# Order of VectorE's steps at the end of a delta rule and the start of a soft mixture; a second norm applied by ScalarE

### What is the reference?

```python
# block 3: gated delta rule, over 256 tokens of each sequence
def step(S, inp):
    q_t, k_t, v_t, a_t, b_t = inp
    ...
    Sk = jnp.einsum('bij,bj->bi', S, k_t)
    S = a * (S - b * (Sk[:, :, None] * k_t[:, None, :])) + b * (v_t[:, :, None] * k_t[:, None, :])
    o = jnp.einsum('bi,bij->bj', q_t, S)
    return (S, o)
...
o = o.swapaxes(0, 1) * gate
return o @ Wo.T + bo

# block 4: soft mixture, 16 experts x 64 slots
x = _layernorm(x, norm_g, norm_b)
se = _layernorm(slot_embeds, slot_g, slot_b) * scale
logits = jnp.einsum('bnd,esd->bnes', x, se)
dispatch = jax.nn.softmax(logits, axis=1)
combine = jax.nn.softmax(logits.reshape(x.shape[0], x.shape[1], -1), axis=-1)
slots = jnp.einsum('bnd,bnes->besd', x, dispatch)
gate = jax.nn.gelu(jnp.einsum('besd,edf->besf', slots, Wg) + bg[None, :, None, :], approximate=False)
up = jnp.einsum('besd,edf->besf', slots, Wu) + bu[None, :, None, :]
eout = jnp.einsum('besf,efo->beso', gate * up, Wd) + bd[None, :, None, :]
...
return jnp.einsum('bns,bso->bno', combine, eout)
```

### Which lines change?

The first inverse of G is turned behind the third inversion of F. In G's last levels the fifth level's inversion comes ahead of the first norm's statistics, which are cut in two calls. VectorE takes the slot maxima of unit 0 behind G's outputs of the states, and its token maxima behind G's second scores; TensorE turns the maxima behind the second scores. The second norm's variance moves ahead of unit 1's maxima, its inverse root on GpSimd ahead of the split of unit 1's maxima, and it is applied by ScalarE (behind unit 0's combine weights) where VectorE did it in unit 1. The rows of unit 0 are copied ahead of G's addition. TensorE computes the second slot logits of unit 1 ahead of its token logits.

```diff
--- before.py
+++ after.py
@@ -1705,8 +1705,8 @@
                 norm.inverse_root(pool, nc, 0, exponent)
                 split_maxima(0)
                 scale_tokens(0)
+                norm.inverse_root(pool, nc, 1, exponent)
                 split_maxima(1)
-                norm.inverse_root(pool, nc, 1, exponent)
                 for u in range(UNITS):
                     if u == TURN:
                         split_turned()
@@ -1979,8 +1979,8 @@
                 slot_logits(0, 1)
                 second_values(G)
                 token_logits(0)
+                second_scores(G)
                 turn_maxima(0)
-                second_scores(G)
                 outputs(G)
                 shift_tokens(0)
                 project_out(G)
@@ -1988,8 +1988,8 @@
                 spread_sums(0)
                 shift_slots(0)
                 slot_logits(1, 0)
+                slot_logits(1, 1)
                 token_logits(1)
-                slot_logits(1, 1)
                 slots(0)
                 for u in range(1, UNITS):
                     shift_tokens(u)
@@ -2172,6 +2172,8 @@
                         for j in range(2):
                             slot_sums(u + 1, j)
                     combined(u)
+                    if u == 0:
+                        norm.shift(act, nc, X, XN, 1).then_inc(s["xn1"], 1)
                 act.wait_ge(s["en0"], 1)
                 nc.scalar.activation(en[:, :], en[:, :], ACT.Exp).then_inc(s["en"], 1)
 
@@ -2360,9 +2362,9 @@
                 start.weigh_decays(dve)
                 start.lower(dve)
                 start.first_inverse_turned(dve, v)
-                start.first_inverse(dve)
                 invert(F, 2)
                 turn_inverse(F, 2)
+                start.first_inverse(dve)
                 values(F)
                 level_down(F, 3)
                 level_down(G, 0)
@@ -2387,36 +2389,35 @@
                 outputs(F)
                 level_down(G, 4)
                 add_out(F, 0)
+                level_up(G, 4)
                 dve.wait_ge(F.s["xadd"], 1)
-                norm.variance(dve, nc, X, 0, -1)
-                level_up(G, 4)
+                norm.statistics(nc, X, 0)
                 level_down(G, 5)
+                norm.variance_of_statistics(dve, nc, 0, -1)
                 level_up(G, 5)
                 weigh_first_values(G)
                 split_first(0)
                 split_first(1)
                 first_scores(G)
-                slot_max(0)
                 second_values(G)
                 states_outputs(G)
+                slot_max(0)
+                second_scores(G)
                 token_max(0)
-                second_scores(G)
                 copy_max_rows(0)
                 outputs(G)
                 split_shift(0)
+                copy_rows(0)
                 add_out(G, 1)
+                dve.wait_ge(G.s["xadd"], 1)
+                norm.variance(dve, nc, X, 1, -1)
                 for u in range(UNITS):
                     if u:
                         copy_slots(u - 1)
-                    copy_rows(u)
-                    if u == 1:
-                        norm.shift_on_vector(dve, nc, X, XN, 1).then_inc(s["xn1"], 1)
+                        copy_rows(u)
                     if u + 1 < UNITS:
                         slot_max(u + 1)
                         token_max(u + 1)
-                        if u == 0:
-                            dve.wait_ge(G.s["xadd"], 1)
-                            norm.variance(dve, nc, X, 1, -1)
                         copy_max_rows(u + 1)
                         split_shift(u + 1)
                     if u == TURN:
```

### What did one profiled run look like?

The page is one execution under the profiler, slowest core; times in us unless marked ns, Lnnn a source line. Parts: engine busy times, 40 slices in busy tenths (PEclk is TensorE's granted clock), DMA queues, the critical chain, the costliest instruction groups (busy, mean ns, idle before and its releaser), DMA issues.

```text
span 381.3 us, 6088 instructions; the slowest of 8 cores (377.3 to 381.3 us)
## 1 busy us (share of the span) xinstructions
PE 351.6 (92%) x2067; PEld 277.7 (73%) x2067; DVE 261.9 (69%) x625; ACT 223.8 (59%) x458; POOL 183.5 (48%) x219
## 2 busy tenths in 40 slices
PE   6899899999999999999999889978789998999983
PEld 2534377676877778787878779867567775999982
DVE  5675789999777636486776776536686875745555
ACT  3888978576889667787452730123457775544310
POOL 2003455577868667696770262213047575635300
PEclk9999999999999999999999999969999998999997
DMA  6783382000000000000000795000300000000001
GB/s 154 178 223 84 74 247 77 0 1 2 1 1 2 0 0 3 1 0 2 0 0 2 212 295 158 0 3 0 113 0 3 0 2 0 3 2 0 2 2 55
DMA packets 18942, 18.07 MB, mean 47 GB/s; under 512 B 2720, under 2 KB 15360, under 8 KB 18784
## 3 DMA queue, kind: packets, MB, share of 16 engines
q1 hardware_dynamic: 18768, 17.62, 16.9%
q10 hardware_dynamic: 144, 0.07, 0.1%
HBM read 17.15 MB, written 0.52 MB: 46 GB/s over the span
## 4 chain that ended last, share of the span: by engine, by line
PE 62%; DVE 17%; issue 4%; ACT 4%; POOL 2%; POOLq 0%; DVEq 0%; ACTq 0%
PE bank L132 7%; PE bank L134 7%; PE bank L133 7%; PE bank L2028 4%; PE bank L2044 4%; PE bank L1924 3%; PE bank L1737 3%; DVE m_hs L1356 2%; PE bank L1044 2%; PE bank L1046 2%; PE bank L1045 2%; PE bank L1845 2%; PE bank L1847 2%; PE bank L1846 2%; PE bank L1748 1%
## 5 line engine op out<-in xcount | busy, mean ns | idle before, releaser
L1221 POOL TENSOR_TENSOR m_hT_low<-m_hs,m_hT_high 128x512 fp32r<-128x512 f32 x63 | 85.3, 1358 | 41.8 <-ACT m_hT_high L1148 41.7
L1356 DVE TENSOR_TENSOR m_hs<-m_hs,bank 128x512 f32<-128x512 f32 x64 | 43.5, 682 | 34.8 <-ACT m_hs L1142 23.1
L1148 ACT CAST m_hT_high<-m_hs 128x512 fp32r<-128x512 f32 x64 | 39.6, 618 | 15.9 <-DVE m_hs L1356 15.9
L1142 ACT ACTIVATE m_hs<-bank 128x512 f32<-128x512 f32 x64 | 38.3, 599 | 11.1 <-PE bank L134 10.9
L2191 ACT ACTIVATE second_work<-bank,kept_bg 128x256 f32<-128x256 f32 x32 | 13.4, 470 | 27.2 <-PE bank L134 27.2
L2462 DVE SCALAR_TENSOR_TENSOR second_work<-bank,kept_bu,second_work 128x256 f32<-128x256 f32 x32 | 14.0, 480 | 18.9 <-ACT second_work L2191 18.8
L1044 PE MATMUL bank<-m_hT_high,down_high 128*128 128x512 f32 x60 | 23.9, 399 | 0.2 <-DVE stage L1364 0.2
L1045 PE MATMUL bank<-m_hT_low,down_high 128*128 128x512 f32 x60 | 23.6, 393 | 0.0
L1046 PE MATMUL bank<-m_hT_high,down_low 128*128 128x512 f32 x60 | 23.6, 393 | 0.0
L2110 ACT ACTIVATE first_work<-bank,l_shift 128x256 f32<-128x256 f32 x32 | 14.8, 477 | 5.7 <-DVE l_shift L2300 5.7
L2028 PE MATMUL bank<-wd,second_work 128*128 128x128 f32 x128 | 17.0, 275 | 1.1 <-DVE second_work L2476 1.1
(11 more groups left out here) (560 smaller groups left out, 1099.4 us busy)
## 6 DMA issues: line engine op xcount, KB each, us to landing
stage<-in_w_gate_dram SPq DMA_DIRECT2D x8, 256.0 KB, 5.5
stage<-in_w_up_dram SPq DMA_DIRECT2D x8, 256.0 KB, 5.7
stage<-in_w_down_dram SPq DMA_DIRECT2D x8, 256.0 KB, 8.0
wg<-in_Wg_dram SPq DMA_DIRECT2D x1, 2048.0 KB, 12.6
wu<-in_Wu_dram SPq DMA_DIRECT2D x1, 2048.0 KB, 20.4
second_work<-in_bd_dram SPq DMA_DIRECT2D x1, 1024.0 KB, 4.9
const<-in_const_dram SPq DMA_DIRECT2D x1, 704.0 KB, 7.1
se<-in_slots_dram SPq DMA_DIRECT2D x1, 512.0 KB, 9.0
```

The costliest lines, as they stand in the source:

```text
L1142: nc.scalar.activation(hs[m % DEPTH][:, :], gate_bank[m % 2][:, :], ACT.Silu).then_inc(s["silu"], 1)
L1148: nc.scalar.copy(hT[m % DEPTH][0][:, :], hu[m % DEPTH]).then_inc(s["hh"], 1)
L1221: nc.gpsimd.tensor_tensor(hT[m % DEPTH][1][:, :], hu[m % DEPTH], hT[m % DEPTH][0][:, :].bitcast(F32), ALU.subtract).then_inc(s["h"], 1)
L1356: v.tensor_tensor(hu[m % DEPTH], hs[m % DEPTH][:, :], up_bank[m % 2][:, :], ALU.mult).then_inc(s["hu"], 1)
```

### How fast was the old version?

| | |
|---|---|
| median of 3 executions | 381.27 us (380.35 to 382.9) |
| the profiled execution | 383.05 us |
| its span, slowest core (core 2) | 381.3 us; the cores from 377.3 to 381.3 |
| mean granted TensorE clock, cores 0 to 7 | 0.997, 0.991, 0.981, 0.998, 0.997, 0.988, 0.994, 0.990 |
| busy share | PE 92%, DVE 69%, ACT 59%, POOL 48% |

### Faster or slower?

The edit saved 1.3% of the run time.

The changed kernel takes 377.01 us (median of 4 executions, 375.46 to 378.95), against 382.07 us for the kernel before (4 executions, 380.35 to 382.9): a ratio of 0.987, with a 95% interval of 0.984 to 0.990. It is faster by 1.3%, 5.1 us between the medians. 377.01 lies inside the range forecast, 0.3 us from the 376.7 named. In most executions of the experiments further on, one or both dies stood at a lower clock ahead of the delta rule (a mean of 0.92 in the cores touched), so their slowest cores' times, medians of 392 to 394 us, with 396 to 397 us for the kernel before timed beside them, don't compare with 377.

A forecast was written before the change was run, and what follows sets the result against it. The bounding chain of waits changes hands between TensorE and VectorE, then TensorE alone from unit 2 on. Terms of 0.6 + 0.2 + 2.0 + 1.5 = 4.3 us gave 377.0 us; a spared clock loss made it 376.7, range 374.3 to 379.3 us.

The forecast's parts named there:

- The inversion ahead of the first norm's statistics: Delta rule, G's last levels: the fifth inversion, no longer behind the first norm's statistics, starts 0.6 us sooner.
- the moved transpose: Delta rule: turning G's first inverse behind F's third inversion brings about 0.2 us, an estimate.
- The maxima of unit 0 behind two short steps: Around G's second values: they come 1.3 us sooner, but the second scores wait for ScalarE's copy; nothing counted.
- The danger named with it: Ahead of G's second scores: TensorE, idle over 1 us, gets half the clock for 10 us; end near 383.0 us.
- The variance out of the path ahead of unit 1's token shift: Mixture, VectorE: second norm's variance falls into a gap; with earlier rows and slot logits, unit 1's shift comes 2.0 us sooner.
- The norm applied by ScalarE: Mixture, unit 1's shift to the next: without VectorE's 2.37 us application, 7.55 us falls to 6.0, a gain of 1.5 us.
- From unit 2 on TensorE alone bounds the time: Mixture from unit 2 on: TensorE alone sets the pace, one unit in 6.01 us.
- The clock, of which shorter waits of TensorE might spare a part: Slowest core, 248 to 257 us, clock at 0.6: shorter TensorE waits may spare part of the loss, 0.3 us forecast.

### Why was the prediction right?

**The main cause.** The kernel became faster mainly because VectorE's work for the second norm left the path of the mixture's units 1 and 2, together with an order that gives VectorE the slot logits of unit 1 and TensorE the rows of unit 0 sooner. With these four steps of the mixture undone together and those in the delta rule kept, cores with the full clock ended 3.5 us later, of the 4.35 us by which the whole change moved their end. With only the norm's two parts put back it was 1.8 us, with only the order of the logits 0.7 us.

**The inversion ahead of the first norm's statistics, and the moved transpose: 0.6 and 0.2 us forecast.** Measured at the second group's first values, in cores with the full clock: 0.6 and 0.2 us, 0.8 together. Both sizes were right. One step of the reasoning was not: the first norm does end 2 us later, but TensorE was said to reach the turned tokens later still. It reached them 0.55 us after the norm had started and waited 0.25 us for a tile three times, so that its four products took 1.48 us instead of 0.60. That cost nothing in the end, because the chain goes through ScalarE's copies there: two products on, 0.77 us of the lead were back.

**The maxima of unit 0 behind two short steps: nothing forecast.** G's second values came some 1.4 us earlier, counted from the last products ahead of the delta rule (from 54.33 to 52.13 us, less the 0.8 already gained), and the second scores waited for ScalarE's copy all the same. With this part alone put back the end moved by 0.1 us. Right. The danger named with it, half the clock for 10 us behind TensorE's longer wait ahead of the second scores, did not come: the wait was 1.23 us, and the granted clock was 1.00 from 257 to 278 us in all eight cores.

**The variance out of the path ahead of unit 1's token shift: 2.0 us forecast.** Of the 3.2 us by which that shift came earlier, 0.85 stood at the group's projection already, so this term measured 2.3. The reason given named the variance first, with earlier rows and slot logits beside it. Put back alone, the late variance cost that shift only 0.6 us, and the old order of the logits 0.9; all four steps of the mixture cost it 2.3. The variance's 1.7 us stand on the path in full only where late rows and slot logits have used up VectorE's slack. The sum was nearly right; the weight the text gave to the variance was too large. What the rows' earlier copy is worth by itself was not measured.

**The norm applied by ScalarE: 1.5 us forecast.** This term was mis-sized. The step from unit 1's shift to unit 2's fell from 7.39 to 6.16 us, 1.2 us. The forecast took 7.55 us from a chain of waits whose first row, at 277.05, starts at the instruction, while the later ones start 0.16 us behind theirs (282.07 in the timeline is 282.23 in the chain of the same core), and it took 6.0 us for the new step, which came to 6.16. Part of this term also needs the other: with the norm put back on VectorE alone, the end moved by only 0.8 us, since the variance was early and the application itself took 2.07 instead of 2.44 us; with the variance late, ScalarE's taking it over is worth 0.1 us. That TensorE covers the later dispatch held: the dispatch ended at 274.87, and the token logits started at 275.02.

**The two errors cancel.** 2.3 and 1.2 measured are 3.5 us, as were 2.0 and 1.5. That is luck, and so is a part of the 0.3 us between the time named and the one measured: the forecast was 4.6 us below 381.27, the median of three executions, and the gain measured is 5.1 us below 382.07, the median with a fourth execution of 382.87 us.

**From unit 2 on TensorE alone bounds the time, so that the lead stays.** Right: the lead at unit 2's shift, 4.4 us, is the lead at the end, 4.35.

**The clock, of which shorter waits of TensorE might spare a part: 0.3 us forecast.** Before, two of the eight cores were at a granted clock of 0.67 to 0.68 in the stretch from 248 to 257 us, that is, for part of it at the lower level of 1.2 GHz, and 1.7 and 1.8 us behind the others at unit 1's token shift (70.74 and 70.89 against 69.06). The fall came after TensorE had waited 1.1 and 0.6 us for VectorE; core 3 had the same waits, 1.13 and 0.61 us, and kept its clock, so they don't suffice for it. After, they were 0.51 and 0.61 us. The Trainium skill, in "TensorE: Matmul & The Clock Gate", Part 1, says that this gate passes either half the clock or all of it; in this stretch the trace agrees, with eight products of line 1751 in 2.02 us in core 2, where core 3 took 1.13 for them. After, none of the eight cores lost the clock in this stretch, nor did any of the 48 cores in the profiles of the six kernels with a part undone, all of which have the early inversion. Before, one more core (core 1) stood at 0.87 from 265 to 278 us and lost 0.25 us; after, none did there. Falls at the end of the mixture stayed (three of eight cores before): after, four of eight cores had 0.72 from 312 to 318 us and ended 1.7 us later (168.95 against 167.3). So 5.1 us between the medians are 4.35 of order, and probably a part of the 1.8 us of a fall that has gone; that the shorter waits made it go was argued and not isolated, for no kernel ran with the inversion alone undone.

### What carries over to other kernels?

When every engine runs a fixed list, move the work that nobody waits for (here a norm for later units) into a gap that the trace shows, then look at who fed the gap: an early variance was worth 0.6 us at the next token shift by itself and 2.3 us together with the other steps of the mixture, the earlier rows and logits among them. Undo parts in pairs before pricing them: the application of the norm was worth 0.8 us with the variance early and 0.1 us with it late. And count from a fixed point in cores with the full clock: it resolved 0.1 us where the slowest core's times spread by 3.5 us.

### What did the hardware show that was not expected?

VectorE's four applications of the norm, of 128x128 elements each, are the same instruction, but the source view of the kernel before gives them unlike times (ns, least/median/most; core 3):

```profile
L211 DVE TENSOR_SCALAR XN<-X,last_rstd,last_mean x4: 333/452/1439, 276.3 to 278.4; 128x128 f32<-128x128 f32 x4
```

The first, at 276.31, took 570 ns and ended at 276.88, just behind GpSimd's cast (276.19 to 276.80); the second took 1439 ns and ended at about 278.2, just behind GpSimd's subtraction (276.88 to 278.16); the last two took 335 and 333 ns. By their length over 333 ns, the first two spent some 1.3 us waiting, as far as these ends show for GpSimd's instructions. In the kernel with the norm alone put back on VectorE the cast ended 0.07 us after the first had started (at 273.82), and the first took 335 ns; only the second was long (1299 ns, to 275.31, just behind the subtraction's end at 275.22), and the four took 2.07 us in all. The Trainium skill, in "SBUF — State Buffer", section "Who interferes with whom", gives a reason: VectorE and GpSimd share a pair of ports to SBUF, a tensor_scalar can be of the kind that takes it, and whichever comes first holds it for its whole instruction while the other "fully blocks". The trace agrees in the ends named above. The same section says that ScalarE waits for nobody; here its four took 1.66 us under the new order, with GpSimd's cast beside them from 273.22, and 1.65 us for the first norm. So the move from VectorE to ScalarE also took the norm away from GpSimd, which the forecast hadn't seen: it used the 2.37 us as VectorE's own work, where four times 0.33 us would be 1.3 (an estimate: no trace has all four undisturbed).
